# Re-cutting the edge groups of a graph layer: a stride of groups for each chunk of nodes, looped two strides at a time

## The chip, the cores and the metric

The kernel runs on one core of a Trainium2 chip. The metric is the device time of one execution in microseconds. Three runs of the kernel before took 6415.39 to 6422.2 us, with a median of 6417.67 us.

## The reference, cut to what matters

A table x of 12,500 nodes with 256 features goes through two graph convolutions and then a small mixture of experts. The edges come sorted by their destination: 100,000 pairs, the same pairs turned round, and a loop for every node, 212,500 in all.

```python
_s = jax.random.randint(..., (100000,), 0, 12500)
_d = jax.random.randint(..., (100000,), 0, 12500)
src = jnp.concatenate([_s, _d, _loop]); dst = jnp.concatenate([_d, _s, _loop])
_o = jnp.argsort(dst, stable=True)
...
def gcn_conv(x, W, b, src, dst, n_nodes):      # adds one more loop for each node
    norm = dinv[s] * dinv[d]
    xw = x @ W
    out = segment_sum(xw[s] * norm[:, None], d, num_segments=n_nodes)
    return out + b
out = relu(batch_norm(gcn_conv(layernorm(x), W1, b1, ...), gamma1, beta1))
out = relu(batch_norm(gcn_conv(out, W2, b2, ...), gamma2, beta2) + identity)
```

The sum x + out is normalised again and sent through six experts of three layers, two of them for each node, chosen by a router.

## The kernel before, in words

The kernel never multiplies by W before it gathers. It writes rows that are already scaled with dinv ("messages", in HBM, one table for each layer), sums the rows of a node's neighbours on chip, and multiplies the sums by W afterwards.

Nodes are cut into NCH = 28 chunks of CH = 448. Edges are cut into groups of GE = 512, that is CPG = 4 gathers of 128 edges. `sizes` (L35) gives their number NG and the STRIDE, the number of groups in which the sum of one chunk is sure to be complete: for 212,500 edges 416 groups (the last one with 20 edges; the host pads src with 0 and dst with -1, L1845) and a stride of 16, so STRIDES = 26.

A preparing stage turns the edge tables round, counts the degree of each node in DSTEPS = NG * 4 / 16 = 104 steps (`deg_step`, L998: two operations on DVE, L1003 and L1005, then eight products on PE, L1516), and writes the first messages. Then `aggregate` runs once for each layer, on all engines at once:

- POOL (`gathers`, L581) issues one indirect DMA of 128 rows for each gather (L593) into a ring of eight slots. It waits until the slot of eight gathers ago has been used.
- ACT stages the indices for eight gathers at a time (L716) and copies a group's sums out of PSUM (`keep_window`, L727).
- PE (`fast`, L1585) waits for each slot, multiplies it with a one-hot matrix of the destinations (L1591) and so sums 512 edges into a window of 64 nodes; it then turns the window of the group before (L1488).
- DVE (`fast`, L1081) makes the one-hot matrices (L1077) and adds the turned window to the sums `acc` (L1088).

When a stride has passed, the linear layer of an earlier chunk runs between the groups. Its steps hang on hooks of `strides` (L366), which loops over a stride in two small loops of two turns each, four groups a turn, and calls `middle` after the first and `end` after the second:

```python
for g in range(3):
    stride(g)
if STRIDES > 3:
    with eng.Fori(3, STRIDES) as g:
        stride(g)
```

PE begins the linear layer of chunk g - 2 in the middle of stride g and finishes it at the end (`lin_begin`, `lin_finish`, L1616 and L1622). At the same end DVE scales it (`scale`, L1114, operation L1120) and takes the statistics of chunk g - 3 (`stats`, L1122, operation L1126), for which ACT adds the bias (`add_bias`, L735, operation L739). After the last group the chunks that are left, 24 to 27, follow in a tail: PE L1648, DVE L1146, ACT L750. The statistics of all chunks give the batch norm, and the next stage waits for it.

What follows the second layer (router, scatter of rows, experts) is touched neither by the change nor by the argument.

Of the kernel before, what the change touches and what calls it, by code (L numbers as in the profile page):

```python
# [17 lines left out]
P = 128  # L18
RB = 112
BPC = 4  # L20
CH = RB * BPC
# [4 lines left out]
GWIN = 256  # L26
DCH = 16
TB = 2
TOK = P * TB
# [5 lines left out]
def sizes(n_nodes, n_edges):  # L35


    n_chunks = -(-n_nodes // CH)
    n_chunks += -n_chunks % 4
    n_groups = -(-n_edges // GE)  # L40
    stride = -(-n_groups // (4 * n_chunks)) * 4
    n_groups += -n_groups % (2 * stride)
    n_tables = -(-(n_groups + 4) // P)
    return n_chunks, n_groups, n_tables, stride

# [28 lines left out]
def gnn_moe(nc, N, E, x, src, dst, W1, b1, W2, b2, gamma1, beta1, gamma2, beta2,  # L74
            rw1, rb1, rw2, rb2, ew1, eb1, ew2, eb2, ew3, eb3, out):
    D = x.shape[1]
    KH = D // P
    NX = ew1.shape[0]
    NCH, NG, NT, STRIDE = sizes(N, E)
    STRIDES = NG // STRIDE  # L80
    NPAD = NCH * CH
    NBLK = NCH * BPC
    NW = -(-NPAD // GWIN)
# [9 lines left out]
    HWIN = 12  # L93
# [8 lines left out]
    TILES = (NPAD + NDUO * (TOK - 1)) // TOK  # L102
    TILES += TILES % 2
    LEVELS = -(-NPAD // TOK)
    assert D == 256 and 3 <= STRIDES <= NCH + 1 and PAIRS >= 4 and NPAD % P == 0 and NHI <= GWIN and LATE < EARLY // 2 and NHI >= 2 * HWIN and NHI % 2 == 0 and NHI // 2 <= P and 2 * (NHI + HWIN) <= 512 and DSTEPS >= 4 and NBLK <= P and NT <= 4 and 0 < TAIL <= CH and rw1.shape[1] == P and TILES <= GWIN and NX <= 8 and KH * TOK <= 512 and TB * D <= 512
# [6 lines left out]
    with ExitStack() as ctx:  # L112
# [250 lines left out]
            for t in range(max(NCH - 4, 4), last):  # L363
                body(t, t % 4)

        def strides(eng, fours, end, middle=None):  # L366


            per = STRIDE // 4

            def stride(g):
                at = 0
                if isinstance(g, int) and g == 0:
                    fours(0)
                    at = 1
                for upto, then in ((per // 2, middle), (per, end)):
                    if upto > at:
                        hold(eng)
                        with eng.Fori(at, upto) as i:
                            fours(g * per + i)  # L380
                        at = upto
                    if then:
                        then(g)

            for g in range(3):
                stride(g)
            if STRIDES > 3:
                with eng.Fori(3, STRIDES) as g:
                    stride(g)

        deg_sums = ps[:, NT, 0:2 * (NHI + HWIN)].rearrange("p (j h) -> p j h", j=2)

        def last_banks(t):

            return 4 if t < STRIDES - 1 or (t - STRIDES) % 2 == 0 else 6

        def half(t, u):

# [263 lines left out]
        def _(act):  # L662
# [45 lines left out]
            def aggregate(layer):  # L708

                done = layer * GATHERS  # L710

                def stage(i, u):

                    wait(act, chunks_used, (i - 1) * (2 * SLOTS) + u * SLOTS + SLOTS + done)
                    hold(act)
                    act.activation(idx_stage[:, u, :], srcidx[:, bass.ds(i * (2 * SLOTS) + u * SLOTS, SLOTS)],  # L716
                                   ACT.Copy).then_inc(stage_ready, 1)

                def stages(i):
                    for u in range(2):  # L720
                        stage(i, u)

                def keep_window(g, u):
                    act.wait_ge(chunks_used, (g + 1) * CPG + done)
                    wait(act, win_turned, g - 1 + layer * NG if not isinstance(g, int) or g > 1 else 0)
                    hold(act)
                    act.activation(win_rows[:, u, :], ps[0:WIN, u, 0:D], ACT.Copy).then_inc(win_kept, 1)  # L727

                def fours(i):
                    for q in range(4):  # L730
                        if q % 2:
# [11 lines left out]
                def stride_end(g):  # L743
                    if not isinstance(g, int) or g >= 3:
                        add_bias(g - 3)

                with act.If(bad == 0):
                    stages(0)
                    strides(act, fours, stride_end)
                    for t in range(max(STRIDES - 3, 0), NCH):  # L750
                        add_bias(t)
                with act.Else():
                    stages(0)
                    with act.Fori(1, NG // 4 + 1) as i:
                        stages(i)
                    with act.Fori(0, NCH) as t:
                        add_bias(t)
# [171 lines left out]
        def _(dve):  # L929
# [138 lines left out]
            def aggregate(run):  # L1068
# [62 lines left out]
                    for q in range(4):  # L1131
                        fast(i * 4 + q, q % 2)

                def stride_end(g):
                    if not isinstance(g, int) or g >= 2:
                        scale(g - 2)
                    if not isinstance(g, int) or g >= 3:
                        stats(g - 3)
# [12 lines left out]

# [333 lines left out]
        def _(pe):  # L1485
# [78 lines left out]
            def aggregate(run):  # L1564
# [66 lines left out]
                    for q in range(4):  # L1631
                        fast(i, q)

                def stride_middle(g):
                    if not isinstance(g, int) or g >= 2:
                        pe.wait_ge(ev_fast, g * STRIDE + run * NG)
                        lin_begin(g - 2)

                def stride_end(g):
                    if not isinstance(g, int) or g >= 2:  # L1640
                        lin_finish(g - 2)
# [219 lines left out]
```

## Time and profile before

| | before |
|---|---|
| median of three runs | 6417.67 us |
| lowest and highest run | 6415.39 and 6422.2 us |
| the profiled execution, its own time | 6409.12 us |
| its span, from the first to the last instruction | 6407.1 us |
| mean granted TensorE clock in it | 0.709 |
| PE busy | 4390.0 us (69%) |
| POOL busy | 3432.5 us (54%) |
| DVE busy | 1940.0 us (30%) |
| ACT busy | 1192.5 us (19%) |
| bytes moved by DMA | 568.06 MB, 89 GB/s on average |

The profile is of one execution. Its rows give an engine, a line of the kernel, an operation and the tiles that it writes and reads; "idle before" is the time for which the engine stood still ahead of an instruction, and the name behind the arrow is what ended that time. "issue" there means that the engine waited for nothing that the profile shows, "remote" that it was released by something whose origin the profile does not name. PEld are the weight loads of PE, which run beside its products. A busy share of the whole span is an average over stages: preparing to about 250 us, layer 1, a pass over the nodes between the layers, layer 2 from about 2820 us, and the experts from about 5300 us.

### The profile page before, as it was taken

The numbers are of one execution on the slowest core, as the hardware profiler recorded it, in microseconds if no ns is written. First come the engines' busy times: TensorE is split into PE (matmuls) and PEld (weight loads), VectorE is DVE, ScalarE is ACT, GpSimd is POOL, SyncE is SP. The second block draws the span as 40 slices with busy tenths as digits, with TensorE's granted clock in tenths as the row PEclk, the third lists the DMA queues.
The fourth block names the chain that finished last, engine by engine and source line by source line (L and its number), as shares of the span: only waits on it lengthen the run. The fifth ranks groups of instructions, "written<-read, shape, count | busy, mean of one in ns | idle before, by whom it ended". The sixth has DMA issues, their size and how long they took to land. (4 is left out here: it accounts for less than half of the span.)

```text
span 6407.1 us, 77947 instructions
## 1 busy us (share of the span) xinstructions
PE 4390.0 (69%) x14346; PEld 2144.8 (33%) x14347; DVE 1940.0 (30%) x6975; ACT 1192.5 (19%) x2762; POOL 3432.5 (54%) x3661
## 2 busy tenths in 40 slices
PE   4566666666667766666766666666666665559999
PEld 3322222222222222232222222222222223448888
DVE  9411111111111111151112122212112126656665
ACT  5100000000000000020000000000000005535554
POOL 0266666666666666656666666666666661321111
PEclk5567666766676666666666767766676766679999
DMA  3643233333333333343333332333323332321111
GB/s 98 215 113 89 87 89 87 89 90 88 88 88 89 89 88 88 85 117 89 89 88 89 88 88 87 88 88 88 89 87 88 89 88 70 108 74 47 49 50 45
DMA packets 265567, 568.06 MB, mean 89 GB/s; under 512 B 67391, under 2 KB 139937, under 8 KB 265506
## 3 DMA queue, kind: packets, MB, share of 16 engines
q0 software_dynamic: 171264, 466.46, 24.9%
q1 hardware_dynamic: 94242, 100.94, 5.6%
q8 instruction: 19, 0.31, 0.0%
q14 instruction: 42, 0.34, 0.0%
HBM read 507.06 MB, written 60.09 MB: 89 GB/s over the span
## 5 line engine op out<-in xcount | busy, mean ns | idle before, releaser
L593 POOL DMA_INDIRECT ring<-messages,idx_stage x3328 | 3148.8, 946 | 1879.7 <-issue 892.5
L1591 PE MATMUL ps<-ring,onehot_mem 128*64 128x256 f32 x6656 | 2799.6, 545 | 1244.8 <-DMA ring<-messages,idx_stage 568.0
L1591 PEld LDWEIGHTS ps<-ring,onehot_mem 128*64 128x64 f32 x6656 | 955.1, 181 | 2731.4 <-DMA ring<-messages,idx_stage 1575.0
L1088 DVE TENSOR_TENSOR acc<-acc,ps 128x128 f32 x832 | 240.1, 289 | 3781.2 <-remote 1943.9
L727 ACT ACTIVATE win_rows<-ps 64x256 f32<-64x256 f32 x832 | 313.2, 377 | 2233.3 <-PE ps L1591 1049.4
L1077 DVE TENSOR_SCALAR onehot_mem<-iota_bf,tables 128x64 f32<-128x64 bf16 x3344 | 646.5, 268 | 204.3 <-issue 144.0
L1488 PE MATMUL ps<-ident,win_rows 64*128 64x64 f32 x1664 | 338.4, 296 | 391.9 <-ACT win_rows L727 312.9
L716 ACT ACTIVATE idx_stage<-tables 128x8 int32 (+1 forms) x420 | 87.2, 208 | 2302.9 <-PE ps L1591 1058.0
L1488 PEld LDWEIGHTS ps<-ident,win_rows 64*128 64x128 f32 x1664 | 206.7, 174 | 894.3 <-issue 894.3
L1796 PE MATMUL ps<-acc 128*128 128x256 f32 x2048 | 467.1, 380 | 2.2 <-issue 1.4
L652 POOL DMA_INDIRECT out_dram<-acc x128 | 127.7, 998 | 601.7 <-DVE acc L1441 419.0
L1796 PEld LDWEIGHTS ps<-acc 128*128 128x128 f32 x2048 | 384.6, 190 | 55.7 <-issue 2.9
L1612 PE MATMUL ps<-acc,wconv 128*128 (+1 forms) x448 | 283.1, 776 | 6.1 <-DVE rows_mem L1120 3.9
L1811 PE MATMUL ps<-acc 128*128 128x256 f32 x1024 | 231.9, 379 | 0.0
L1811 PEld LDWEIGHTS ps<-acc 128*128 128x128 f32 x1024 | 193.8, 189 | 27.7
L1412 DVE TENSOR_SCALAR acc<-ps,acc 128x256 f32<-128x256 f32 x256 | 123.8, 483 | 157.8 <-issue 80.6
L900 ACT ACTIVATE acc<-ps,acc 128x256 f32<-128x256 f32 x256 | 119.4, 466 | 229.7 <-PE ps L1796 219.9
L876 ACT ACTIVATE acc<-acc 128x1029 f32 x128 | 135.8, 1062 | 69.8 <-issue 69.8
L1488 PE MATMUL ps<-ident,rows_mem 112*128 112x112 f32 (+1 forms) x336 | 67.0, 372 | 112.7 <-DVE rows_mem L1271 93.3
L1612 PEld LDWEIGHTS ps<-acc,wconv 128*128 128x128 f32 x448 | 107.2, 262 | 91.8 <-issue 84.3
L1441 DVE SCALAR_TENSOR_TENSOR acc<-ps,acc 128x256 f32<-128x256 f32 x256 | 112.1, 480 | 15.6 <-PE ps L1811 7.3
L1441 DVE SCALAR_TENSOR_TENSOR acc<-acc 128x256 f32<-128x256 f32 x256 | 112.6, 482 | 6.6
(250 smaller groups left out, 2195.3 us busy)
## 6 DMA issues: line engine op xcount, KB each, us to landing
ring<-messages,idx_stage POOLq DMA_INDIRECT x3328
rows_mem<-in_x_dram SPq DMA_DIRECT2D x62, 448.0 KB, 4.6
acc<-routed_rows SPq DMA_DIRECT2D x64, 264.0 KB, 3.0
messages<-dinvT SPq DMA_DIRECT2D x28, 448.0 KB, 6.6
dinvT<-in_x_dram SPq DMA_DIRECT2D x22, 448.0 KB, 4.1
dinvT<-dinv_row SPq DMA_DIRECT2D x28, 224.0 KB
messages<-ring SPq DMA_DIRECT2D x14, 448.0 KB, 3.2
messages<-rows_mem SPq DMA_DIRECT2D x14, 448.0 KB, 3.2
```

The costliest lines, as they stand in the source:

```text
L593: pool.indirect_dma_start(out=slots[:, s, :], out_offset=None, in_=t_dram[layer], in_offset=bass.IndirectOffsetOnAxis(ap=idx_stage[:, u, s ...
L652: pool.indirect_dma_start(out=out, out_offset=bass.IndirectOffsetOnAxis(ap=out_idx[:, u, b:b + 1], axis=0), in_=yrow[u][:, b, :], in_offse ...
L727: act.activation(win_rows[:, u, :], ps[0:WIN, u, 0:D], ACT.Copy).then_inc(win_kept, 1)
L876: act.activation(we[u][x][:, 0:EA].unsqueeze(1), wx[:, bass.ds(e, 1), 0:EA], ACT.Copy).then_inc(expert_a, 1)
L1077: last = dve.tensor_scalar(onehot[:, u, j, 0:WIN], iota_bf[:, 0:WIN], relT[:, bass.ds(g * CPG + j, 1)], None, ALU.is_equal)
L1088: dve.tensor_tensor(sums(w, WIN), sums(w, WIN), ps[:, 2 + u, 0:KH * WIN].rearrange("p (k w) -> p k w", k=KH), ALU.add).then_inc(ev_fast, 1)
L1441: last = dve.scalar_tensor_tensor(out=yrow[u][:, b, :], in0=terms[b], scalar=wsel[:, u, x, b:b + 1], in1=into[b], op0=ALU.mult, op1=ALU.add)
L1488: return pe.transpose(out, in_, ident[0:n, 0:n])
L1591: pe.matmul(ps[0:WIN, u, 0:D], onehot[:, u, j, 0:WIN], slots[:, s, :], start=j == 0, stop=j == CPG - 1).then_inc(chunks_used, 1)
L1612: last = pe.matmul(ps[:, bank + m, 0:CH], wconv[:, run, k, m * P:(m + 1) * P], acc[:, k, bass.ds(t * CH, CH)], start=k == 0, stop=k == KH - 1)
L1796: last = pe.matmul(ps[:, 1 + 2 * x + m, 0:TOK], w_of(u, x, layer, k, m * P, (m + 1) * P), rhs[:, k, :], start=k == 0, stop=k == KH - 1)
L1811: last = pe.matmul(ps[:, 5 + x, b * D:(b + 1) * D], h2T[x][:, k, b * P:(b + 1) * P], w_of(u, x, 2, k, 0, D), start=k == 0, stop=k == KH - 1)
```

## The change

In its own words, the change makes 392 groups of edges a layer out of 416, with strides of 14 groups for a chunk of nodes, looped two at a time, with four places for the linear layer. In the code, `sizes` computes the stride from n_chunks alone, in steps of two groups, and the number of groups is then a whole stride for each chunk. 200,000 edges (391 groups) give a stride of 14 and 392 groups; the 212,500 edges of this reference (416 groups) give a stride of 16 and 448 groups.

`strides` is replaced by `supers`, which goes over two strides at a time in four small loops, cut at the quarters, with a hook behind each. PE begins the linear layer of one chunk behind the first quarter and finishes it behind the second, then the next chunk's behind the third and fourth. DVE takes the statistics of the chunk before and scales a chunk behind the second quarter, and again behind the fourth. ACT adds the bias behind the first and the third. Since there is now a stride for each chunk, two chunks (26 and 27) are left for the tail.

```diff
-    stride = -(-n_groups // (4 * n_chunks)) * 4
-    n_groups += -n_groups % (2 * stride)
+    stride = -(-n_groups // (2 * n_chunks)) * 2
+    n_groups = n_chunks * stride
...
-    STRIDES = NG // STRIDE
+    SUPERS, FOURS = NCH // 2, STRIDE // 2
+    CUTS = [-(-FOURS * n // 4) for n in (1, 2, 3, 4)]
...
-        def strides(eng, fours, end, middle=None):
...
+        def supers(eng, fours, hooks):
+            def super_stride(g):
                 at = 0
                 if isinstance(g, int) and g == 0:
                     fours(0)
                     at = 1
-                for upto, then in ((per // 2, middle), (per, end)):
+                for upto, hook in zip(CUTS, hooks):
                     if upto > at:
                         hold(eng)
                         with eng.Fori(at, upto) as i:
-                            fours(g * per + i)
+                            fours(g * FOURS + i)
                         at = upto
-                    if then:
-                        then(g)
+                    if hook and (not isinstance(g, int) or g > 0):
+                        hook(g * 2 - 2)
+            for g in range(2):
+                super_stride(g)
+            with eng.Fori(2, SUPERS) as g:
+                super_stride(g)
...
-            return 4 if t < STRIDES - 1 or (t - STRIDES) % 2 == 0 else 6
+            return 4 if t < NCH - 1 else 6
...
-                    strides(act, fours, stride_end)
-                    for t in range(max(STRIDES - 3, 0), NCH):
+                    supers(act, fours, (bias_before, None, add_bias, None))
+                    for t in range(NCH - 3, NCH):
                         add_bias(t)
...
+                def scale_first(t):
+                    if not isinstance(t, int) or t > 0:
+                        stats(t - 1)
+                    scale(t)
+
+                def scale_second(t):
+                    stats(t)
+                    scale(t + 1)
...
-                    strides(dve, fours, stride_end)
+                    supers(dve, fours, (None, scale_first, None, scale_second))
...
-                    for t in range(max(STRIDES - 2, 0), NCH):
-                        if t > 0:
-                            stats(t - 1)
+                    for t in range(NCH - 2, NCH):
+                        stats(t - 1)
                         scale(t, last_banks(t))
...
+                def begin_first(t):
+                    pe.wait_ge(ev_fast, (t + 2) * STRIDE + run * NG)
+                    lin_begin(t)
+
+                def begin_second(t):
+                    pe.wait_ge(ev_fast, (t + 3) * STRIDE + run * NG)
+                    lin_begin(t + 1)
+
+                def finish_second(t):
+                    lin_finish(t + 1)
...
-                    strides(pe, fours, stride_end, stride_middle)
+                    supers(pe, fours, (begin_first, lin_finish, begin_second, finish_second))
                     turn_window(NG - 1, (NG - 1) % 2)
...
-                    for t in range(STRIDES - 2, NCH):
-                        wait(pe, lin_scaled[run], t if t == STRIDES - 2 else t - 1)
+                    for t in range(NCH - 2, NCH):
+                        wait(pe, lin_scaled[run], NCH - 2)
```

The first place is DVE in the preparing stage, where the turned edge tables are kept and cut into digits for the degree count. Before:

```order
L967 CAST acc<-ps 128x512 x3
L967 CAST acc<-ps 128x256
L977 TENSOR_SCALAR acc<-acc 128x1792
L978 CAST acc<-acc 128x1792
L990 TENSOR_SCALAR acc<-acc 128x26
L993 TENSOR_TENSOR acc<-acc 128x1664
```

And now:

```order
L965 CAST acc<-ps 128x512 x3
L965 CAST acc<-ps 128x384
L975 TENSOR_SCALAR acc<-acc 128x1920
L976 CAST acc<-acc 128x1920
L988 TENSOR_SCALAR acc<-acc 128x28
L991 TENSOR_TENSOR acc<-acc 128x1792
```

The last row is 4 * NG columns wide: 1664 for 416 groups, 1792 for 448. The row above it has a column for every 16 groups, 26 and then 28.

The second place is PE at the end of a layer: the second small loop of the last stride, the linear layer's second half, the turn of the last window and the tail. Before:

```order
L379 REGISTER_ALU
L379 COMPARE_AND_BRANCH
L1612 MATMUL ps<-acc,wconv 128x448 x2
L388 REGISTER_ALU
L388 COMPARE_AND_BRANCH
L1488 MATMUL ps<-ident,win_rows 128x64 x2
L1612 MATMUL ps<-acc,wconv 128x448 x16
```

And now:

```order
L378 REGISTER_ALU
L378 COMPARE_AND_BRANCH
L1612 MATMUL ps<-acc,wconv 128x448 x2
L386 REGISTER_ALU
L386 COMPARE_AND_BRANCH
L1488 MATMUL ps<-ident,win_rows 128x64 x2
L1612 MATMUL ps<-acc,wconv 128x448 x8
```

L388 (now L386) closes the loop over strides. Behind it stood four chunks of four products, and now two; the profile counts each of these float32 products twice.

## Rows read from the trace of the kernel before

**Rows 1.** The page's head: span, and busy time of the engines.

```profile
span 6407.1 us, 77947 instructions
PE 4390.0 (69%) x14346; PEld 2144.8 (33%) x14347; DVE 1940.0 (30%) x6975; ACT 1192.5 (19%) x2762; POOL 3432.5 (54%) x3661
```

**Rows 2.** The gathers' line in layer 1, then in layer 2: ns, first and last start.

```profile
L593 POOL DMA_INDIRECT ring<-messages,idx_stage x1664: 940/946/1297, 252.0 to 2712.3; - x185
...
L593 POOL DMA_INDIRECT ring<-messages,idx_stage x1664: 940/946/1021, 2818.3 to 5288.1; - x185
```

**Rows 3.** Timeline in layer 2: start us, us, engine, operation, [idle before, releaser].

```profile
3504.77 0.95 POOL L593 DMA_INDIRECT ring<-messages,idx_stage  x1 [0.30 <-issue]
...
3506.02 0.95 POOL L593 DMA_INDIRECT ring<-messages,idx_stage  x1 [0.30 <-issue]
3509.27 0.38 ACT L727 ACTIVATE win_rows<-ps 64x256 f32<-64x256 f32 x1 [12.26 <-remote]
...
3509.88 0.94 POOL L593 DMA_INDIRECT ring<-messages,idx_stage  x1 [2.91 <-remote]
```

**Rows 4.** Stretches: length, busy PE, PEld, DVE, ACT, POOL, PEclk, DMA share, GB/s.

```profile
3000.00:3400.00 400.00, 277.54 (x709) 104.17 (x707) 78.74 (x346) 36.17 (x108) 255.13 (x270) 0.66 0.30 88
5145.00:5285.00 140.00, 97.13 (x247) 36.39 (x246) 27.98 (x123) 12.45 (x38) 88.44 (x94) 0.66 0.30 87
2710.50:2716.50 6.00, 4.15 (x10) 1.16 (x8) 1.09 (x6) 0.19 (x1) 2.11 (x3) 0.50 0.59 79
5286.50:5292.00 5.50, 2.67 (x9) 0.96 (x8) 1.03 (x5) 0.38 (x1) 1.96 (x3) 0.76 0.68 83
```

**Rows 5.** Timeline of PE's weight loads at the end of layers 1 and 2.

```profile
2712.21 0.29 PEld L1591 LDWEIGHTS ps<-ring,onehot_mem 128*64 128x64 f32 x2 [0.77 <-issue]
2713.62 0.29 PEld L1591 LDWEIGHTS ps<-ring,onehot_mem 128*64 128x64 f32 x2 [1.13 <-DMA ring<-messages,idx_stage]
2715.67 0.29 PEld L1591 LDWEIGHTS ps<-ring,onehot_mem 128*64 128x64 f32 x2 [1.76 <-DMA ring<-messages,idx_stage]
2716.98 0.29 PEld L1591 LDWEIGHTS ps<-ring,onehot_mem 128*64 128x64 f32 x2 [1.02 <-DMA ring<-messages,idx_stage]
...
5287.90 0.19 PEld L1591 LDWEIGHTS ps<-ring,onehot_mem 128*64 128x64 f32 x2 [1.18 <-issue]
...
5292.72 0.29 PEld L1591 LDWEIGHTS ps<-ring,onehot_mem 128*64 128x64 f32 x2 [1.01 <-DMA ring<-messages,idx_stage]
```

**Rows 6.** DVE in the degree count: its line, two steps in time, a table pass.

```profile
L1003 DVE TENSOR_TENSOR acc<-acc x104: 1054/1065/1091, 39.3 to 158.1; 128x1024 bf16<-128x1024 bf16 x104
...
118.97 1.06 DVE L1003 TENSOR_TENSOR acc<-acc 128x1024 bf16<-128x1024 bf16 x1
...
120.12 1.07 DVE L1003 TENSOR_TENSOR acc<-acc 128x1024 bf16<-128x1024 bf16 x1
...
L979 DVE TENSOR_SCALAR acc<-acc 128x1792 int32<-128x1792 int32 x1 | 1.1, 1095 | 0.0
```

**Rows 7.** Timeline of DVE in the tails of layers 1 and 2: scalings.

```profile
2727.54 1.09 DVE L1120 TENSOR_TENSOR rows_mem<-ps,dinvT 128x896 f32<-128x896 f32 x1 [0.91 <-issue]
...
2738.25 1.07 DVE L1120 TENSOR_TENSOR rows_mem<-ps,dinvT 128x896 f32<-128x896 f32 x1
...
5304.14 1.09 DVE L1120 TENSOR_TENSOR rows_mem<-ps,dinvT 128x896 f32<-128x896 f32 x1 [2.61 <-issue]
...
5307.73 1.07 DVE L1120 TENSOR_TENSOR rows_mem<-ps,dinvT 128x896 f32<-128x896 f32 x1
...
5314.86 1.07 DVE L1120 TENSOR_TENSOR rows_mem<-ps,dinvT 128x896 f32<-128x896 f32 x1
```

**Rows 8.** The page's groups: PE's products: busy us, mean ns of one | idle before.

```profile
L1591 PE MATMUL ps<-ring,onehot_mem 128*64 128x256 f32 x6656 | 2799.6, 545 | 1244.8 <-DMA ring<-messages,idx_stage 568.0
...
L1488 PE MATMUL ps<-ident,win_rows 64*128 64x64 f32 x1664 | 338.4, 296 | 391.9 <-ACT win_rows L727 312.9
...
L1612 PE MATMUL ps<-acc,wconv 128*128 (+1 forms) x448 | 283.1, 776 | 6.1 <-DVE rows_mem L1120 3.9
```

More of the change, by code:

```diff
@@ L104, in gnn_moe @@
     LEVELS = -(-NPAD // TOK)
-    assert D == 256 and 3 <= STRIDES <= NCH + 1 and PAIRS >= 4 and NPAD % P == 0 and NHI <= GWIN and LATE < EARLY // 2 and NHI >= 2 * HWIN and NHI % 2 == 0 and NHI // 2 <= P and 2 * (NHI + HWIN) <= 512 and DSTEPS >= 4 and NBLK <= P and NT <= 4 and 0 < TAIL <= CH and rw1.shape[1] == P and TILES <= GWIN and NX <= 8 and KH * TOK <= 512 and TB * D <= 512
+    assert D == 256 and SUPERS >= 4 and FOURS >= 4 and PAIRS >= 4 and NPAD % P == 0 and NHI <= GWIN and LATE < EARLY // 2 and NHI >= 2 * HWIN and NHI % 2 == 0 and NHI // 2 <= P and 2 * (NHI + HWIN) <= 512 and DSTEPS >= 4 and NBLK <= P and NT <= 4 and 0 < TAIL <= CH and rw1.shape[1] == P and TILES <= GWIN and NX <= 8 and KH * TOK <= 512 and TB * D <= 512
     t_dram = [nc.dram_tensor(f"messages_{n}", (NPAD, D), F32, kind="Internal").ap() for n in (1, 2)]
@@ L364, in in_fours @@
                 body(t, t % 4)
-        def strides(eng, fours, end, middle=None):
-            per = STRIDE // 4
-            def stride(g):
+        def supers(eng, fours, hooks):
+            def super_stride(g):
                 at = 0
@@ L379, in stride @@
                         with eng.Fori(at, upto) as i:
-                            fours(g * per + i)
+                            fours(g * FOURS + i)
                         at = upto
-                    if then:
-                        then(g)
[L385 to L389, printed above, removed]
+                    if hook and (not isinstance(g, int) or g > 0):
[4 more added lines that the diff above has]
+                super_stride(g)
         deg_sums = ps[:, NT, 0:2 * (NHI + HWIN)].rearrange("p (j h) -> p j h", j=2)
         def last_banks(t):
-            return 4 if t < STRIDES - 1 or (t - STRIDES) % 2 == 0 else 6
+            return 4 if t < NCH - 1 else 6
         def half(t, u):
@@ L741, in add_bias, with bias_before @@
                     last.then_inc(lin_biased[layer], 1)
-                def stride_end(g):
-                    if not isinstance(g, int) or g >= 3:
-                        add_bias(g - 3)
+                def bias_before(t):
+                    if not isinstance(t, int) or t > 0:
+                        add_bias(t - 1)
                 with act.If(bad == 0):
                     stages(0)
-                    strides(act, fours, stride_end)
-                    for t in range(max(STRIDES - 3, 0), NCH):
+                    supers(act, fours, (bias_before, None, add_bias, None))
+                    for t in range(NCH - 3, NCH):
                         add_bias(t)
@@ L1132, in fours @@
                         fast(i * 4 + q, q % 2)
[L1134 to L1138, printed above, removed]
+                def scale_first(t):
+                    if not isinstance(t, int) or t > 0:
+                        stats(t - 1)
[3 more added lines that the diff above has]
+                    scale(t + 1)
                 with dve.If(bad == 0):
@@ L1632, in fours @@
                         fast(i, q)
[L1634 to L1641, printed above, removed]
+                def begin_first(t):
[6 more added lines that the diff above has]
+                    lin_finish(t + 1)
                 with pe.If(bad == 0):
-                    strides(pe, fours, stride_end, stride_middle)
+                    supers(pe, fours, (begin_first, lin_finish, begin_second, finish_second))
                     turn_window(NG - 1, (NG - 1) % 2)
                     pe.wait_ge(ev_fast, NG * (run + 1))
-                    for t in range(STRIDES - 2, NCH):
-                        wait(pe, lin_scaled[run], t if t == STRIDES - 2 else t - 1)
+                    for t in range(NCH - 2, NCH):
+                        wait(pe, lin_scaled[run], NCH - 2)
                         for m in range(KH):
```

## The prediction

> **What bounds the kernel now.** I read the views in the order in which they narrow the question. The head of the page first: PE is busy 69% of 6407.1 us and nothing else comes near a full span [rows 1], so no engine as such is the bound, and the stages have to be read one by one. The two aggregations are the largest of them, and the gathers show their extent: 1664 in each layer, from 252.0 to 2712.3 and from 2818.3 to 5288.1 us [rows 2]. That is 2460.3 / 1663 = 1.479 and 2469.8 / 1663 = 1.485 us a gather, 1.482 on average, 5.93 us a group of four. Together they are 4930 of 6407 us, so what a group costs, times the number of groups, is most of this kernel.
>
> What sets 1.482? The timeline [rows 3] shows gathers starting 1.25 us apart as long as nothing holds POOL (0.95 us busy, 0.30 us between), and then a pause: ACT comes to its window copy (L727) late, at 3509.27, after 12.26 us without work, and POOL waits 2.91 us for a freed slot. So 1.25 us is the issue pace and 0.23 us a gather the share of these pauses. The 16 DMA engines are not the bound: 0.30 of their time at 88 GB/s from 3000 to 3400 us [rows 4].
>
> The end of each layer looks different, and that is the part that matters here. The reference has 100,000 + 100,000 + 12,500 = 212,500 edges; 415 groups hold 212,480 of them, so group 415 has 20 edges and the rest of it is padding. Padding has source 0: of its four gathers three read row 0 of the messages 128 times, and one does so 108 times. In the last 6 us of either layer the DMA engines' busy share doubles to 0.59 and 0.68 while the bytes fall to 79 and 83 GB/s [rows 4], and PE's weight loads that wait for these gathers stand 1.41, 2.05 and 1.31 us apart in layer 1, in all 4.77 us for three; in layer 2 4.82 us for three [rows 5].
>
> **The change, part by part.** First its words against its code. The words say 392 groups. sizes() gives 392 for 200,000 edges. For 212,500 it gives a stride of ceil(416 / 56) x 2 = 16, as before, and 28 x 16 = 448 groups. The built program says the same: the table pass is 1792 = 4 x 448 columns wide, where it was 1664 = 4 x 416. So each layer gets 32 groups more, and as the edges are the same, all 32 are padding.
>
> *128 gathers of row 0 more in each layer.* Their price is read where the trace has such gathers. 131,072 bytes at 79 and 83 GB/s [rows 4] are 1.66 and 1.58 us; the landings give 4.77 / 3 = 1.59 and 4.82 / 3 = 1.61 us [rows 5]. I take 1.61. The bounds: below, 1.482, the pace of any gather [rows 2], if padding costs no more than edges; above, 1.61 + 0.23 = 1.84, if the pauses come on top. I take 1.61 without the pauses, because eight slots are in flight: at 1.61 us each a pause of 3 us leaves the DMA engines enough to do. Sum: 2 x 128 x 1.61 = 412.2 us.
>
> The Trainium skill (DMA: Bandwidth & Descriptors, section Bandwidth) prices a transfer issued from GpSimd by its size alone, 0.95 us for 64 KB and 6.15 us for 1 MB, with no term for how often one address is read; an estimate on the line between the two, for 128 KB, is 1.3 us for any rows. By that table a gather of row 0 would cost what any other does, and the sum would be that of the first rival below, 6792 us. The trace differs in the two places that it has, with 79 and 83 GB/s at twice the DMA share [rows 4].
>
> *PE in these groups.* A group costs PE 8 x 0.545 + 2 x 0.296 = 4.95 us and a chunk's linear layer 8 x 0.776 = 6.2 us in 16 groups, 0.4 a group [rows 8]: 5.35 us beside 4 x 1.61 = 6.44 us of landings. It is covered. DVE and ACT have less to do in a group than PE and are covered with it. If the cover were gone, two chunks would cost 12.4 us a layer.
>
> *The degree count.* DSTEPS goes from 104 to 112. These steps stand one behind the other on DVE, 1.15 us apart, from 39.3 us on with no idle time before them, and the whole first layer stands behind them [rows 6]. 8 x 1.15 = 9.2 us. The table passes grow from 1792 to 1920 columns; four of 1.1 us by 7% are 0.3 us. Together 9.5 us, all on the path.
>
> *The tail.* Two chunks instead of four are left when the last group is done. In the tail the scalings (L1120) stand 3.57 us apart in either layer [rows 7]: (5314.86 - 5304.14) / 3 and (2738.25 - 2727.54) / 3. Two fewer are 7.1 us a layer, 14.3 us in all, gained. Chunks 24 and 25 move into the padding groups, where landings cover them as above.
>
> *The moved steps.* Linear layer, scaling, bias and statistics keep their count for a chunk and issue no DMA. Begin and finish of the linear layer keep their distance of eight groups; the bias now comes eight groups behind its scaling and the statistics eight behind the bias, so no engine waits for a step just issued: queued behind ACT's bias are the index staging (L716) and window copies (L727), and they are not made later. I cost them at nothing. The four small loops in the large one in place of two leave each small loop at two turns of four groups. How code lies may shift the pauses: the two layers, which are two copies of that code, differ by 1.485 - 1.479 = 0.006 us a gather [rows 2], 10 us in 1664 gathers. I keep 20 us to either side for that.
>
> The sum: 412.2 + 9.5 - 14.3 = +407.4 us on the profiled execution of 6409.1 us. The median of the runs, 6417.7 us, is 8.6 us above that execution; with it the forecast is 6825 us.
>
> **The rivals.** *Padding costs what any gather costs.* For it: three gathers at a layer's end, where nothing follows them, are a thin sample, and 1.61 is only 0.13 over 1.482. Against it: the doubled DMA share in both layers. 2 x 128 x 1.482 = 379.4; +374.6 in all, 6792 us.
>
> *The queue on row 0 grows worse when it lasts.* At the layer's end never more than four such gathers are under way, in the new groups up to eight. The longest distance, 2.05 us [rows 5], would then be the rule: 524.8; +520.0 in all, 6938 us. For it: this distance is in the middle of the three, not at the end. Against it: the bytes per microsecond are nearly the same in both layers and do not fall towards the end.
>
> *The words hold, 392 groups.* This is the rival on the other side. It decides at 392 x 512 = 200,704 edges: at or below that the stride is 14. Then 24 groups a layer go, 2 x 96 x 1.482 = 284.5 us, six degree steps (6.9), the tables (0.3) and the tail (14.3): 306 us less, 6112 us. For it speaks only that it was said. Against it: with 200,000 edges the last 25 groups of either layer of the kernel before would be padding, and from 5145 to 5285 us, where they would stand, the DMA share is 0.30 at 87 GB/s, as in the middle of the layer [rows 4]; and the columns of the built program.
>
> **How the numbers follow.** The forecast, 448 groups at 1.61 us or near it, 0.69; padding like any gather 0.17; worse queue 0.12; 392 groups 0.02. The first two reach from 6792 less some of the 20 us to 6825 + 2 x 128 x 0.23 = 6884 with the pauses on top: I give 6785 to 6890, which leaves out the worse queue, the 392 groups and the edges of the rest, some 0.2. A measurement of this kernel can tell about 0.2%, 13 us, from no change. Faster by more than that is the last rival alone, 0.02; no case ends within it, and 0.01 is left for what I have not thought of; slower 0.97.
>
> **What would show it.** Right: 2 x 1792 gathers; 112 degree steps and a first gather near 261 us; in each layer about 1660 gathers at 1.48 us and then some 206 us with the DMA share near 0.6 at about 80 GB/s, PE waiting for gathers; two scalings in each tail. Wrong: 1568 gathers a layer; a DMA share of 0.30 to the layer's end (the first rival); landings 2 us apart (the second); or a pace of the first 1660 gathers off by more than 0.02 us, which would mean that the loops' order matters after all.

## The result, and the profile after

The change made the kernel slower: 6828.1 us, the median of eight runs (6824.7 to 6834.2), beside 6416.97 us for the kernel before (6408.6 to 6422.2). The ratio is 1.0642 [1.0631, 1.0654]. The forecast was 6825 us. The profiled execution took 6826.9 us, 417.8 us more than that of before.

The head of the page after, to lay beside [rows 1]:

```profile
span 6825.1 us, 81855 instructions
...
PE 4696.7 (69%) x15050; PEld 2236.4 (33%) x15051; DVE 2013.2 (29%) x7311; ACT 1224.5 (18%) x2858; POOL 3684.5 (54%) x3917
...
DMA  3633333333333333953333333333332375231111
```

The shares are nearly those of before, since more of the same work is done: POOL has 3917 instructions in place of 3661, 256 more, which are the 2 x 128 gathers. The last line is the DMA engines' busy share in 40 slices. It stands at 3 through both layers (once at 2), and at the end of either, where the padding lies, at 9 and 7.

The gathers' line in layer 1, then in layer 2 (ns, first and last start), for [rows 2]:

```profile
L591 POOL DMA_INDIRECT ring<-messages,idx_stage x1792: 942/948/1297, 260.3 to 2924.8; - x200
...
L591 POOL DMA_INDIRECT ring<-messages,idx_stage x1792: 942/948/1022, 3032.2 to 5702.4; - x200
```

So it is 448 groups, not 392. In layer 1, gather 1660, the last with only real edges, starts at 2714.64, in layer 2 at 5490.09: up to there the pace is 1.479 and 1.482 us a gather, as before. The 132 that follow take 210.1 and 212.4 us, 1.59 and 1.61 each.

Stretches of the kernel after, with the columns of [rows 4]: the middle of layer 2, then the padding of either layer.

```profile
3200.00:3600.00 400.00, 272.46 (x702) 100.54 (x703) 78.25 (x352) 36.35 (x108) 255.30 (x269) 0.67 0.31 88
2720.00:2920.00 200.00, 144.35 (x320) 46.47 (x318) 35.48 (x161) 16.80 (x50) 118.23 (x126) 0.57 1.00 80
5500.00:5700.00 200.00, 145.92 (x320) 46.89 (x318) 36.98 (x156) 16.94 (x49) 118.77 (x126) 0.57 0.84 80
```

POOL issues 126 gathers in 200 us of padding, where it issues 269 in 400 us of edges. The bytes fall from 88 to 80 GB/s while the DMA engines' busy share goes from 0.31 to 1.00 and 0.84. PE has 54 to 56 us of every 200 left. Why the share differs between the layers, at the same bytes, stays open.

PE's weight loads in the padding of layer 2, for [rows 5]:

```profile
5624.68 0.29 PEld L1591 LDWEIGHTS ps<-ring,onehot_mem 128*64 128x64 f32 x2 [1.51 <-DMA ring<-messages,idx_stage]
5626.64 0.29 PEld L1591 LDWEIGHTS ps<-ring,onehot_mem 128*64 128x64 f32 x2 [1.68 <-DMA ring<-messages,idx_stage]
5628.28 0.29 PEld L1591 LDWEIGHTS ps<-ring,onehot_mem 128*64 128x64 f32 x2 [1.35 <-DMA ring<-messages,idx_stage]
5629.33 0.29 PEld L1488 LDWEIGHTS ps<-ident,win_rows 64*128 64x128 f32 x2 [0.76 <-issue]
5630.00 0.29 PEld L1591 LDWEIGHTS ps<-ring,onehot_mem 128*64 128x64 f32 x2 [0.38 <-issue]
5631.61 0.29 PEld L1591 LDWEIGHTS ps<-ring,onehot_mem 128*64 128x64 f32 x2 [1.33 <-DMA ring<-messages,idx_stage]
```

Each of them waits for a landing, except the first of a group, which comes after the turning of a window (L1488). From 5624.68 to 5631.61 four gathers pass: 1.73 us each. Over the settled part of the padding a group of four mostly takes 6.3 to 6.9 us, and the mean over the last 120 gathers of either layer is 1.64 a gather.

The degree count, for [rows 6]:

```profile
L1001 DVE TENSOR_TENSOR acc<-acc x112: 1061/1136/1231, 39.5 to 167.6; 128x1024 bf16<-128x1024 bf16 x112
```

112 steps in place of 104; the last starts at 167.6 in place of 158.1. DVE, and PE's next linear layer, in the tail of layer 1, for [rows 7]:

```profile
2940.96 0.29 DVE L1086 TENSOR_TENSOR acc<-acc,ps 128x128 f32 x1 [2.71 <-PE ps L1488]
2941.33 1.15 DVE L1124 BATCH_NORM_STATS2 bnst<-acc  x2
2942.40 1.07 DVE L1118 TENSOR_TENSOR rows_mem<-ps,dinvT 128x896 f32<-128x896 f32 x1
...
2943.62 7.95 PE L1612 MATMUL ps<-acc,wconv 128*128 128x448 f32 x16 [2.80 <-DVE rows_mem L1118]
...
2948.66 1.09 DVE L1118 TENSOR_TENSOR rows_mem<-ps,dinvT 128x896 f32<-128x896 f32 x1 [2.60 <-issue]
...
2952.24 1.07 DVE L1118 TENSOR_TENSOR rows_mem<-ps,dinvT 128x896 f32<-128x896 f32 x1
...
2955.85 1.69 DVE L1167 BATCH_NORM_AGGREGATE bn_mv<-bnst 128x2 f32<-128x168 f32 x2
```

Behind the last sum (L1086) the statistics of a chunk now come first and the scaling second (`scale_second`), and to the next scaling there are 6.26 us, then 3.58.

Where the 418 us between the two spans lie, stage by stage (starts and ends of these rows in both traces, us):

| stage | before | after | difference |
|---|---|---|---|
| start to the first gather | 252.0 | 260.3 | +8.3 |
| layer 1, first to last gather | 2460.3 | 2664.5 | +204.2 |
| last gather to the last product of L1591 | 5.8 | 12.0 | +6.1 |
| last product to the batch norm | 23.8 | 19.1 | -4.7 |
| batch norm to the first gather of layer 2 | 76.5 | 76.3 | -0.2 |
| layer 2, first to last gather | 2469.8 | 2670.3 | +200.5 |
| last gather to the last product | 5.7 | 12.1 | +6.4 |
| last product to the batch norm | 24.6 | 19.7 | -5.0 |
| batch norm to the end | 1088.7 | 1090.9 | +2.3 |

### The profile page after: what moved, and what is told of

Its sections match the earlier page's. It is cut to its first block and busy times, and to the rows that moved or that the text cites. A ratio compares the mean times of both kernels' runs of the same rounds, so it can differ in the third digit from the quotient of the medians.

```text
span 6825.1 us, 81855 instructions
## 1 busy us (share of the span) xinstructions
PE 4696.7 (69%) x15050; PEld 2236.4 (33%) x15051; DVE 2013.2 (29%) x7311; ACT 1224.5 (18%) x2858; POOL 3684.5 (54%) x3917
## 5 line engine op out<-in xcount | busy, mean ns | idle before, releaser
L591 POOL DMA_INDIRECT ring<-messages,idx_stage x3584 | 3399.5, 949 | 2032.4 <-issue 984.7
L1591 PE MATMUL ps<-ring,onehot_mem 128*64 128x256 f32 x7168 | 3056.0, 548 | 1325.3 <-DMA ring<-messages,idx_stage 720.3
L1591 PEld LDWEIGHTS ps<-ring,onehot_mem 128*64 128x64 f32 x7168 | 1019.4, 181 | 2976.5 <-DMA ring<-messages,idx_stage 1859.1
L1086 DVE TENSOR_TENSOR acc<-acc,ps 128x128 f32 x896 | 258.8, 289 | 4169.3 <-remote 2081.5
L725 ACT ACTIVATE win_rows<-ps 64x256 f32<-64x256 f32 x896 | 338.0, 378 | 2489.2 <-PE ps L1591 1108.6
L1075 DVE TENSOR_SCALAR onehot_mem<-iota_bf,tables 128x64 f32<-128x64 bf16 x3600 | 691.9, 269 | 168.7 <-issue 130.9
L1488 PE MATMUL ps<-ident,win_rows 64*128 64x64 f32 x1792 | 366.3, 297 | 423.7 <-ACT win_rows L725 334.2
L1488 PEld LDWEIGHTS ps<-ident,win_rows 64*128 64x128 f32 x1792 | 223.8, 174 | 971.1 <-issue 971.1
L1612 PE MATMUL ps<-acc,wconv 128*128 (+1 forms) x448 | 298.4, 810 | 7.9 <-DVE rows_mem L1118 5.6
L1488 PE MATMUL ps<-ident,rows_mem 112*128 112x112 f32 (+1 forms) x336 | 66.6, 370 | 105.9 <-DVE rows_mem L1271 91.2
L1001 DVE TENSOR_TENSOR acc<-acc 128x1024 bf16<-128x1024 bf16 x112 | 125.9, 1140 | 0.0
```

What stands on the lines that cost most here:

```text
L591: pool.indirect_dma_start(out=slots[:, s, :], out_offset=None, in_=t_dram[layer], in_offset=bass.IndirectOffsetOnAxis(ap=idx_stage[:, u, s ...
L1001: dve.tensor_tensor(oh_lo[u], iota_rep[:, 0:LOW, 0:2].unsqueeze(1).to_broadcast(pairs), loT[:, here].rearrange("p (a j) -> p a j", j=2).un ...
L1075: last = dve.tensor_scalar(onehot[:, u, j, 0:WIN], iota_bf[:, 0:WIN], relT[:, bass.ds(g * CPG + j, 1)], None, ALU.is_equal)
L1086: dve.tensor_tensor(sums(w, WIN), sums(w, WIN), ps[:, 2 + u, 0:KH * WIN].rearrange("p (k w) -> p k w", k=KH), ALU.add).then_inc(ev_fast, 1)
L1488: return pe.transpose(out, in_, ident[0:n, 0:n])
L1591: pe.matmul(ps[0:WIN, u, 0:D], onehot[:, u, j, 0:WIN], slots[:, s, :], start=j == 0, stop=j == CPG - 1).then_inc(chunks_used, 1)
```

## Experiments

My theory was that the number of groups alone makes the loss, and that a gather of padding is dear because all of it reads row 0. The rivals: that padding costs more for another reason (fewer sums, the end of the edges), and that the new order of the loops has a part in it. The runs were made on several chips and at several times, so they are compared by the ratio to runs of the kernel before that were made beside them. That took 6353.6 us beside the spread sources, the count alone and both runs of the loops, 6411.3 beside the eight rows and the 200,000 edges, 6401.8 beside the deeper buffers and 6410.8 beside the sixteen slots.

**The padding's sources spread.** The host fills src behind the edges with the sources of real edges; everything else is the kernel after.

```diff
+            if name == "src":
+                padded[a.shape[0]:] = a[:rows - a.shape[0]]
```

> The changed kernel, with 448 groups, but the padding's sources are those of real edges in place of row 0. My theory: the 128 padding gathers more of a layer are slow (1.63 us each) because all of them read one row. Spread over the table they go at 1.48 us like any gather: 2 x 128 x 0.15 = 38 us less than the changed kernel, 6790 us (6780 to 6800), with a DMA share near 0.30 to the layer's end. Rival, as the size table of the DMA page has it, that the rows read do not matter and the end of a layer is slow for its place: 6828 us, within 8, and a DMA share near 0.6 as before.

Measured: 6715.2 us, ratio 1.0567 [1.0553, 1.0582]. The last 132 gathers take 191.1 and 193.0 us, 1.45 and 1.46 each, and the last product comes 4.0 and 3.4 us behind the last gather. The stretches of this kernel, the middle of layer 2 and the padding of either layer:

```profile
3200.00:3600.00 400.00, 272.15 (x726) 103.42 (x725) 79.86 (x355) 37.88 (x112) 259.57 (x275) 0.71 0.31 90
2680.00:2870.00 190.00, 128.25 (x343) 48.79 (x342) 38.42 (x176) 18.01 (x55) 123.65 (x131) 0.71 0.31 90
5400.00:5590.00 190.00, 126.69 (x338) 48.31 (x339) 37.63 (x169) 17.73 (x52) 122.78 (x130) 0.70 0.31 90
```

The padding can no longer be told from edges: 0.31 and 90 GB/s in all three. The ratio is 0.0075 below that of the change, 48 us of 6417. The 38 us of the forecast are in the last 132 gathers (19.0 and 19.3 us less); it had left out the last landings, 8.0 and 8.6 us less. So what padding costs over an edge is the row it reads. The greater part of the loss, 5.67%, is left: it is the groups as such.

**Eight rows in place of one.** The same, with the sources of the first eight edges over and over.

```diff
+            if name == "src":
+                padded[a.shape[0]:] = _np.resize(a[:8], rows - a.shape[0])
```

> The changed kernel, with the padding's sources repeating eight different rows of the table. Theory A: the slowness belongs to one row, and each row serves its share at its own rate; eight of them are enough for the ordinary pace: as with spread sources, 6790 us (6780 to 6800). Theory B: any small set of rows is slow, for it is the repeating that costs: 6815 us or more.

Measured: 6777.1 us, ratio 1.0572 [1.0558, 1.0587], that of the spread padding within the intervals. Its padding in the two layers:

```profile
2720.00:2910.00 190.00, 122.58 (x332) 48.56 (x332) 35.69 (x164) 17.00 (x52) 119.49 (x127) 0.68 0.33 88
5470.00:5655.00 185.00, 124.88 (x328) 46.79 (x329) 37.24 (x165) 17.50 (x52) 118.43 (x126) 0.68 0.30 89
```

Eight rows are enough for the usual pace, so that few rows are read again and again is not by itself slow. Two to seven rows were not tried.

**The count alone.** The loops of before, with the number of groups of the change.

```diff
-    n_groups += -n_groups % (2 * stride)
+    n_groups = n_chunks * stride
```

> The kernel before with its own loops, and 448 groups. My theory: the number of groups is the whole loss, and the loops' order nothing: 6828 us, within 10. Rival, that the order of the four small loops and of scaling and statistics carries a part: more than 12 us away from the changed kernel.

Measured: 6767.5 us, ratio 1.0652 [1.0637, 1.0666], as the change's 1.0642. Padding: 213.0 and 211.3 us for 132 gathers. So the number of groups makes the loss, within the noise. From the last product to the batch norm 16.6 us in both layers, 7.1 and 8.0 less than before. DVE and PE there, in layer 2:

```profile
5657.17 0.29 DVE L1088 TENSOR_TENSOR acc<-acc,ps 128x128 f32 x1 [2.65 <-PE ps L1488]
5657.82 1.09 DVE L1120 TENSOR_TENSOR rows_mem<-ps,dinvT 128x896 f32<-128x896 f32 x1 [0.36 <-issue]
5658.83 1.14 DVE L1126 BATCH_NORM_STATS2 bnst<-acc  x2
...
5659.06 6.25 PE L1612 MATMUL ps<-acc,wconv 128*128 128x448 f32 x16 [2.03 <-DVE rows_mem L1120]
...
5662.40 1.09 DVE L1120 TENSOR_TENSOR rows_mem<-ps,dinvT 128x896 f32<-128x896 f32 x1 [0.91 <-issue]
...
5665.98 1.07 DVE L1120 TENSOR_TENSOR rows_mem<-ps,dinvT 128x896 f32<-128x896 f32 x1
```

Here the scaling stands ahead of the statistics, 0.65 us behind the last sum in place of 1.44, and the next one follows after 4.58 us in place of 6.26. These are 2.5 us, the whole of what layer 1 of the change lacks. But the order itself is only the first part, 0.8 us. The second, 1.7 us, is PE, which makes the linear layers of the last two chunks in one go: 7.95 us in the change and 6.25 here. The stretches from the first scaling to the second, with the columns of [rows 4], of the change, of this kernel, and of layers 1 and 2 of the kernel before:

```profile
2942.40:2948.66 6.26, 5.04 (x9) 2.50 (x10) 2.24 (x6) 1.23 (x2) 0.00 (x0) 0.73 0.01 3
...
5657.82:5662.40 4.58, 3.34 (x9) 1.82 (x10) 3.32 (x7) 1.23 (x2) 2.25 (x54) 1.00 0.01 4
...
2722.96:2727.54 4.58, 3.34 (x9) 1.82 (x10) 3.31 (x6) 1.23 (x2) 0.00 (x0) 1.00 0.02 4
5297.87:5304.14 6.27, 5.03 (x9) 2.50 (x10) 3.31 (x6) 1.23 (x2) 2.25 (x54) 0.73 0.01 3
```

The granted clock, the third column from the end, makes the difference: 4.58 us where it was 1.00 throughout, the higher of its two levels (2.4 GHz), 6.26 and 6.27 where it fell on the way and was 0.73 in the mean. The last line has the old order and the lower clock all the same. Over all runs of this study, the twelve layers with the statistics first have 6.0 to 7.6 us here; of the twelve with the scaling first three have 6.27 and nine 4.58. So the new order goes along with the lower clock, but that it brings it about is not shown.

**The loops alone.** The loops of the change, with the 416 groups of before.

```diff
-    n_groups = n_chunks * stride
+    n_groups += -n_groups % (2 * stride)
...
-    SUPERS, FOURS = NCH // 2, STRIDE // 2
+    SUPERS, FOURS = NG // (2 * STRIDE), STRIDE // 2
+    LAST = 2 * SUPERS - 2
...
-                    for t in range(NCH - 2, NCH):
+                    for t in range(LAST, NCH):
```

> The loops of the changed kernel with the 416 groups of before; four chunks are left for the tail, as before. My theory: the kernel before plus 1 us a layer, since the statistics now stand ahead of the last scaling: 6419 us, within 8. Rival, that the new loops change the pace of the gathers: more than 12 us away from the kernel before.

Measured: 6350.7 us, ratio 0.9995 [0.9986, 1.0004]. The loops are neutral within the interval; only the tail is longer than in the profile of before, by 2.9 and 1.0 us.

**The inner loops written out.** The loops alone, without the small loops on PE, ACT and DVE: do the pauses of 0.23 us a gather come from them?

```diff
-                        hold(eng)
-                        with eng.Fori(at, upto) as i:
+                        for i in range(at, upto):
+                            hold(eng)
                             fours(g * FOURS + i)
```

> As loops_alone, but the small loops of two turns are written out on PE, ACT and DVE, so that 32 groups follow each other without a branch. It asks for the 0.23 us a gather over the issue pace of 1.25. Theory: these pauses come with the branches of the small loops, one a turn on each engine; then most of 2 x 1664 x 0.23 = 765 us goes, 5700 to 6100 us. Rival: they come from the instructions themselves, however they are looped, or from the waits among the engines: 6419 us, within 40.

Measured: 6337.7 us, ratio 0.9974 [0.9964, 0.9984]. It is a gain, but of 0.26%: the pace goes from 1.464 and 1.468 us with the loops to 1.457 and 1.462. The pauses are not the small loops'.

**Both kernels with 200,000 edges.** Every 17th edge is left out, which is the size at which the words of the change hold. First before, whose last 25 groups of 416 are then padding, then the change, with 392 groups and a stride of 14. Both have this edit:

```diff
+    for name in ("src", "dst"):
+        inputs[name] = _np.asarray(inputs[name]).reshape(-1, 17)[:, :16].reshape(-1)
```

> The kernel before on 200,000 edges: every 17th edge is left out, so the output lacks those. It still has 416 groups a layer, 25 of them nearly all padding in place of one. My theory: 96 real gathers a layer become gathers of row 0 and cost 1.63 in place of 1.48 us: 2 x 96 x 0.15 = 29 us more than the kernel before, 6446 us (6435 to 6460), and a DMA share near 0.6 in the last 155 us of a layer. Rival, that the rows read do not matter: 6417 us, within 8.

> The changed kernel on 200,000 edges: every 17th edge is left out. Here its stride is 14 and it has the 392 groups that its words speak of. My theory: against the kernel before on the same edges 24 padding groups a layer go, 2 x 96 x 1.63 = 313 us, six degree steps (7) and about 5 us of tail a layer: 330 us less, 6116 us (6100 to 6140). Rival, that a stride of 14, seven turns cut in two, two, two and one, costs the groups a part of it: above 6150 us.

Measured: 6448.8 us, ratio 1.0061 [1.0045, 1.0076], and 6102.7 us, ratio 0.9522 [0.9507, 0.9538]. Before gets slower with fewer edges, since its 25 groups of padding now read row 0. The change takes 346 us off it. Of the 348 us between the two spans 155.6 and 159.0 lie between the first and the last gather of the layers, 5.9 in either layer between the last gather and the last product, 5.2 and 6.1 behind it, 5.2 ahead of the first gather, 1.7 between the layers and 3.3 at the end. The code of the change is the faster one where it has fewer groups, and its edges keep their pace with a stride of 14, 1.479 and 1.481 us a gather.

**Deeper buffers.** What is the pace of 1.48 us itself made of? In the kernel before, PE's products and its loads waited 209.7 and 92.9 of the 2000 us from 3000 to 5000 for DVE's one-hot matrices. Here these and the turned windows are four deep in place of two; once in the kernel before, once with the loops written out and `scale_second` taking the scaling first.

```diff
-                    make_onehot(g + 2, u)
+                    make_onehot(g + 4, u)
...
-                        fast(i * 4 + q, q % 2)
+                        fast(i * 4 + q, q)
...
-                    wait(pe, ev_fast, g - 1 + run * NG if not isinstance(g, int) or g > 1 else 0)
+                    wait(pe, ev_fast, g - 2 + run * NG if not isinstance(g, int) or g > 2 else 0)
```

> The kernel before (its loops, 416 groups) with the one-hots and the turned windows kept four deep instead of two: the comparison that makes a group's one-hots runs four groups ahead of PE, so PE's first matmul of a group no longer waits for DVE's last one-hot (302 of 2000 us of the part 3000:5000 of before were waits of PE and PEld for them). Theory A (the 0.23 us by which a gather's pace of 1.48 us exceeds the 1.25 us of POOL's issue alone comes from slots that PE frees late because it waits for DVE): half or more of that goes, so 0.12 to 0.23 us x 3328 gathers = 400 to 765 us, a ratio of 0.88 to 0.94. Theory B (the wait for the one-hots is slack that another limit fills, as the gathers' own pace in the ring): under 0.5%, a ratio of 0.995 to 1.0.

> The change's loops over 416 groups with the inner loops written out on PE, ACT and DVE, and the last scaling of a super stride put back ahead of the statistics, and the same four deep one-hots and turned windows. Theory A as for the four deep kernel before, and the two gains add: a ratio of 0.88 to 0.94. Theory B: as without the deeper buffers, a ratio of 0.995 to 1.0; the scaling ahead of the statistics gives 2.5 to 3 us at the end of each layer.

Measured: 6399.3 us, ratio 0.9995 [0.9985, 1.0004], and 6380.4 us, ratio 0.9966 [0.9955, 0.9977]. The groups of PE from 3000 to 5000 us, busy us, mean ns | idle before: of the kernel before,

```profile
L1591 PE MATMUL ps<-ring,onehot_mem 128*64 128x256 f32 x2688 | 1118.0, 540 | 515.0 <-DVE onehot_mem L1077 209.7 <-DMA ring<-messages,idx_stage 208.5 <-issue 81.3
```

and of the kernel before with deeper buffers:

```profile
L1591 PE MATMUL ps<-ring,onehot_mem 128*64 128x256 f32 x2694 | 1225.3, 573 | 315.1 <-DMA ring<-messages,idx_stage 260.1 <-issue 27.0 <-DVE onehot_mem L1077 4.0
```

The wait for DVE went from 209.7 to 4.0 us, and the number of products in the same time from 2688 to 2694. Theory A falls: the groups take the same time with and without this wait. Of the 200 us by which PE's waits ahead of these products fell, 128 us went into busier time of PE (the products take 573 in place of 540 ns, at a granted clock of 0.64 in place of 0.68) and 72 us into longer waits ahead of the turns of the windows. So the lower clock could have taken part of a gain; but with sixteen slots, below, the clock is 0.73, the products take 466 and 494 ns, and the pace hardly moves. In the second kernel, with the old order in the new loops, it is 23.4 us from the last product to the batch norm, where the loops written out without this edit have 25.9 and 26.9, and the deeper buffers alone leave 23.7. Of these 2.5 and 3.5 us the earlier scaling is 1.0; the rest is the clock again, with 4.58 us between the first two scalings in place of 6.25 and 7.11.

**Sixteen slots.** That kernel, with a ring of sixteen slots for gathers and four places of staged indices.

```diff
-SLOTS = 8
+SLOTS = 16
+STG = 8
...
-        slots = ring[:, 0:SLOTS * D].rearrange("p (s f) -> p s f", s=SLOTS)
+        slots = [mem[:, s * D:(s + 1) * D] for mem in (ring, rows_mem) for s in range(SLOTS // 2)]
```

> The deep kernel with the loops written out (416 groups), and now sixteen slots for gathers instead of eight (eight of them in a buffer that is idle in the aggregation), and four places of eight staged indices instead of two. POOL can run sixteen gathers ahead of PE. Theory A (the 0.23 us by which 1.48 exceeds POOL's 1.25 us a gather is lost because eight slots do not last over a pause of some 3 us of the consumers): the pace falls to what PE needs, 5.35 us a group by the profile of before, 1.34 us a gather, or less: 0.10 to 0.23 us x 3328 = 330 to 765 us, a ratio of 0.88 to 0.95. Theory B (the consumers themselves, PE with its waits for ACT's window copies, take 1.48 us a gather on average, and a longer queue only moves the wait): a ratio of 0.99 to 1.0 as without the slots.

Measured: 6378.4 us, ratio 0.9946 [0.9930, 0.9963]. PE's products, its turns of the windows and ACT's window copies from 3000 to 5000 us (the slots lie in two tiles, so the products have two rows):

```profile
L1597 PE MATMUL ps<-rows_mem,onehot_mem 128*64 128x256 f32 x1347 | 453.4, 494 | 5.5 <-DMA rows_mem<-messages,idx_stage 5.0
L1597 PE MATMUL ps<-ring,onehot_mem 128*64 128x256 f32 x1360 | 425.6, 466 | 15.0 <-DMA ring<-messages,idx_stage 7.5 <-issue 4.5 <-DVE onehot_mem L1081 3.0
...
L1494 PE MATMUL ps<-ident,win_rows 64*128 64x64 f32 x678 | 130.8, 283 | 917.5 <-ACT win_rows L728 656.0 <-issue 237.0 <-DVE acc L1092 24.4
L728 ACT ACTIVATE win_rows<-ps 64x256 f32<-64x256 f32 x340 | 127.2, 377 | 1058.1 <-remote 753.1 <-PE ps L1597 152.9 <-issue 144.9
```

PE's products wait 12.5 us in 2000 for gathers and 3 us for DVE, and the layers still take 2447.9 and 2447.3 us from the first gather to the last, 1.472 a gather. PE now waits ahead of its turns, 656 us for ACT's window copies (132.8 in the kernel before), and ACT has 1058 us of idle time ahead of these, 753 of them until something that the profile does not name. In the timeline one of them starts at 3487.72, after 9.46 us without work, and then the turning of the window on PE, a gather on POOL and the sum on DVE start within 0.7 us:

```profile
3487.72 0.38 ACT L728 ACTIVATE win_rows<-ps 64x256 f32<-64x256 f32 x1 [9.46 <-remote]
...
3488.20 0.94 POOL L593 DMA_INDIRECT ring<-messages,idx_stage  x1 [3.71 <-remote]
...
3488.34 0.44 PE L1494 MATMUL ps<-ident,win_rows 64*128 64x64 f32 x2 [7.16 <-ACT win_rows L728]
3488.41 0.29 DVE L1092 TENSOR_TENSOR acc<-acc,ps 128x128 f32 x1 [0.71 <-issue]
```

It is the pause of [rows 3], in a kernel in which PE seldom waits for gathers or one-hot matrices. ACT is not late by itself. Its wait and POOL's end together, at 3487.6 and 3487.5, and both are for the counter that PE raises with every gather used (`chunks_used`). In the semaphore events of the kept trace, which no view prints and which lack some, this counter has none between 3477.49 and 3487.44 and then eight within 0.34 us, though the last product recorded before them starts at 3480.54. In the kernel before ACT's copy at 3509.27 [rows 3] stands behind such an event at 3509.11. What holds the counter back stays open. This kernel has the lowest ratio of the study for 212,500 edges, 0.54% below before; its interval overlaps that of the deeper buffers with the loops written out.

## Why the prediction was right, step by step

**448 groups, not 392.** Right: 2 x 1792 gathers, 112 degree steps. The rival of 392 groups named its threshold, and at 200,000 edges it came out. Its 306 us, worked out from edges at 1.482, stood against a kernel whose last 25 groups were edges, and against that one the ratio of 0.9522 is 307 us; against one where they are padding it is 346.

**The price of padding, 1.61 us.** The working was right and the size nearly so. Steady padding costs 1.64 us; the first groups of it run faster, while the ring fills with gathers of row 0. From gather 1660 to the last product, with the longer wait for the last landings (12 us in place of 6), a layer takes 211.3 and 213.7 us more than before, 1.66 for each of the 128 gathers, where 206.1 stood. That the stages of the table show only 210.3 and 206.9 is luck: the real edges of layer 2 ran 6.9 us faster than before, those of layer 1 0.9. Bytes per second as in [rows 4], 80 for 79 and 83, were a sound base. The DMA share of 0.59 and 0.68 was not: stretches of 6 us at a layer's end hold some time without gathers, and the steady share is 0.84 to 1.00. That the pauses do not come on top held as well: the 1.64 us are a mean over groups with and without them.

**The rule by size.** The Trainium skill (DMA: Bandwidth & Descriptors, section Bandwidth) prices a transfer by its size alone. For spread rows and for eight rows the runs agree that the rows make no difference, since such padding runs at 1.45 to 1.49 us like any gather; for a single row they do not, 1.64. Whether the estimate of 1.3 us would hold for a gather by itself no run shows. The rival worked out from this rule would have held with other sources: its +375 us stand beside the +362 and +366 of the two runs.

**The queue that grows worse.** It did not: 2.05 us [rows 5] was one distance, and bytes stay at 80 GB/s over 200 us of padding.

**PE, DVE and ACT are covered in the padding.** Right: PE is busy 144 and 146 of 200 us there. The clock granted to it was 0.57 in the mean, where it was 0.67 among edges, close to the lower of its two levels (1.2 GHz), in a stretch in which it waits for nearly every gather, and there was still room.

**The degree count, +9.5 us.** Right: by the unrounded starts the last step comes 9.4 us later, 9.2 of it for the eight steps and 0.2 for what stands ahead of them, and the first gather 8.3 us later. What made up the 1.2 us between stays open.

**The tail, -7.1 us a layer.** This term was mis-sized: -4.7 and -5.0 us. I counted scalings and took their distance from [rows 7], and said of the moved steps that "Linear layer, scaling, bias and statistics keep their count for a chunk" and cost nothing. The count holds, and so does the price: with the old order the tail gave 7.1 in layer 1, where the clock is the same in both kernels (the count alone; 8.0 in layer 2, where before had the lower clock). But at the end of the last stride the scaling now stands behind statistics on DVE, 0.8 us later, and PE's next linear layer waits for it; and this linear layer ran in part at the lower granted clock, which was 1.7 us in layer 1. The working had neither.

**The moved steps elsewhere, nothing.** Right: 0.9995 with the loops alone, and the pace of real edges is 0.0005 and 0.004 us a gather lower, inside the 0.006 allowed.

The sum, +407.4, stands against +417.8 measured in the profiled executions: +13 from padding and its last landings, -8 from the pace of the edges, +5 from the tail, -1 from the start, +2 from behind the layers. Between the medians of the runs it is 411.1. The mechanism was right; that the medians come within 4 us of it is also luck, since the misses partly cancel.

## What to carry to other kernels

Work out the counts of a change from the real sizes, in its own rounding, before pricing anything: here the same edit takes 346 us off at 200,000 edges and adds 411 us at 212,500. Padding is work; if it has to be done, let its indices name several rows rather than one, which with eight rows or many was worth 0.7% here and costs nothing on the device. And when steps are moved, write down their order on each engine at the place where nothing hides them, not only their number.

## What the runs showed of the hardware that was not expected

Gathers that all read one row of 1 KB run at 80 GB/s with the DMA engines busy for 0.84 to 1.00 of the time; spread over eight rows they run at 88 and 89 GB/s with 0.33 and 0.30. The busy share thus counts time in which little is moved, and a share near 1.00 did not stand for much traffic. And waits of PE of 209.7 us for DVE and 208.5 for gathers, in a stretch of 2000, were worth 0.05% and some 0.2%, the second not clear of the noise: taken away, the time went to other waits, in the end for the window copies of an engine that is busy for under a tenth of it (ACT, with sixteen slots some 179 us of these 2000), which itself waits for PE's counter.
